# A six-layer decoder with cross-attention networks behind it: the loop over layers written out, waits for constants

## What was changed

The loops of the five engines over the first five layers become loops of the program that writes the instructions, so that each layer's instructions stand one behind the other, and every count that is waited for is a constant. The waits that stood apart become ordinary waits ahead of the instruction that needs them, and the semaphore that only they incremented is gone. The order of the work on each engine, the tiles and the sizes stay.

```diff
-def wait_apart(engine, semaphore, n, passed):
-    engine.wait_ge(semaphore, n)
-    engine.sem_inc(passed, 1)
...
-            with sp.Fori(0, LAYERS - 1) as l:
+            for l in range(LAYERS - 1):
                 seg = body_segment(l)
-                wait_apart(sp, scores_ready, 2 * seg.pair(10), waits_passed)
+                sp.wait_ge(scores_ready, 2 * seg.pair(10))
                 load_self(sp, l + 1)
...
             def pair_turn(seg, s, j):
-                wait_apart(pe, probs_ready, seg.pair(s) * 2 + j + 1, waits_passed)
+                pe.wait_ge(probs_ready, seg.pair(s) * 2 + j + 1)
                 if j == 0:
                     for taken in turned_taken:
                         if not isinstance(seg.pair(s), int) or seg.pair(s) > 0:
-                            wait_apart(pe, taken, seg.pair(s), waits_passed)
+                            pe.wait_ge(taken, seg.pair(s))
...
-            with pe.Fori(0, LAYERS - 1) as l:
+            for l in range(LAYERS - 1):
                 steps(body_segment(l))
             steps(last_segment(), final=True)
...
-                wait_apart(dve, scores_ready, seg.pair(s) * 2 + j + 1, waits_passed)
+                dve.wait_ge(scores_ready, seg.pair(s) * 2 + j + 1)
...
-                wait_apart(dve, bn_ready, n + 1, waits_passed)
+                dve.wait_ge(bn_ready, n + 1)
...
-                wait_apart(pool, inv_ready, seg.pair(s) * 2 + j + 1, waits_passed)
+                pool.wait_ge(inv_ready, seg.pair(s) * 2 + j + 1)
...
-                wait_apart(pool, proj_taken, n_filler + 1, waits_passed)
+                pool.wait_ge(proj_taken, n_filler + 1)
...
```

More of the change, by code:

```diff
@@ L399, in decoder_kernel @@
         bias_added = sem("bias_added")
-        waits_passed = sem("waits_passed")
         E = {n: sem("e_" + n) for n in SIGNALLED}
@@ L468, in _ @@
                              ).then_inc(e_loaded, 16)
-            with sp.Fori(0, LAYERS - 1) as l:
+            for l in range(LAYERS - 1):
                 seg = body_segment(l)
-                wait_apart(sp, scores_ready, 2 * seg.pair(10), waits_passed)
+                sp.wait_ge(scores_ready, 2 * seg.pair(10))
                 load_self(sp, l + 1)
-                wait_apart(sp, scores_ready, 2 * seg.pair(41), waits_passed)
-                wait_apart(sp, bias_added, seg.adds_before + B, waits_passed)
+                sp.wait_ge(scores_ready, 2 * seg.pair(41))
+                sp.wait_ge(bias_added, seg.adds_before + B)
                 load_attw(sp, l + 1)
-                wait_apart(sp, scores_ready, 2 * seg.pair(73), waits_passed)
-                wait_apart(sp, bias_added, seg.adds_before + NORMS, waits_passed)
+                sp.wait_ge(scores_ready, 2 * seg.pair(73))
+                sp.wait_ge(bias_added, seg.adds_before + NORMS)
                 load_mlp(sp, l + 1)
@@ L880, in _ @@
             steps(seg)
-            with act.Fori(0, LAYERS - 1) as l:
+            for l in range(LAYERS - 1):
                 steps(body_segment(l))
@@ L1136, in _ @@
             steps(seg)
-            with dve.Fori(0, LAYERS - 1) as l:
+            for l in range(LAYERS - 1):
                 steps(body_segment(l))
@@ L1235, in _ @@
             steps(seg)
-            with pool.Fori(0, LAYERS - 1) as l:
+            for l in range(LAYERS - 1):
                 steps(body_segment(l))
```

## The computation

```python
# x (4, 256, 128), ctx (4, 256, 64); L = 6 layers, H = 16 heads of D = 64, FF = 512
def _mha(s, t, kv_w, q_w, o_w, o_b, mask):
    k, v = jnp.split(s @ kv_w, 2, axis=-1)
    q = t @ q_w
    k, v, q = (_heads(k), _heads(v), _heads(q))
    scores = jnp.einsum('bhqd,bhkd->bhqk', q, k) * D ** (-0.5)
    scores = jnp.where(mask[:, None] == 0, jnp.float32(-1000000000.0), scores)
    attn = jax.nn.softmax(scores, axis=-1)
    o = jnp.einsum('bhqk,bhkd->bhqd', attn, v)
    ...
    return o @ o_w + o_b

def step(t, p):                                   # one of 6 layers, scanned
    tn = _ln(t, norm_g, norm_b)
    t = _mha(tn, tn, skv, sq, sow, sob, tgt_mask) + t
    tn = _ln(t, norm_g, norm_b)
    t = _mha(src, tn, ckv, cq, cow, cob, src_mask) + t
    tn = _ln(t, pg, pb)
    t = t + (jax.nn.relu(tn @ w1 + b1) @ w2 + b2)
    return (t, None)
out, _ = jax.lax.scan(step, tgt, stacked)
...
# then three networks of single-head cross-attention on ctx, with a residual;
# the second one takes its softmax over queries and ends in a layer norm
```

## The kernel as it stood

| | before |
|---|---|
| time, median of 3 runs (lowest to highest) | 1806.38 us (1805.8 to 1810.73) |
| the profiled execution: time, span | 1802.59 us, 1800.8 us |
| TensorE busy with matmuls (PE) | 1702.9 us, 95% |
| its weight loads (PEld) | 1338.2 us, 74% |
| VectorE (DVE) | 1401.0 us, 78% |
| ScalarE (ACT) | 1323.9 us, 74% |
| GpSimd (POOL) | 948.0 us, 53% |
| mean granted TensorE clock | 0.983 |
| instruction queues q8 and q14 | 2.80 MB and 1.25 MB |

### Its profile

How to read it: one execution, slowest core, us unless ns; L and a number is a source line. 1 busy time by engine, 2 the same in 40 slices (tenths; PEclk the granted TensorE clock), 3 DMA queues, 4 the chain that set the end, 5 groups by cost and what they waited for, 6 DMA issues and landing times.

```text
span 1800.8 us, 59091 instructions
## 1 busy us (share of the span) xinstructions
PE 1702.9 (95%) x18680; PEld 1338.2 (74%) x18680; DVE 1401.0 (78%) x5605; ACT 1323.9 (74%) x4530; POOL 948.0 (53%) x1933
## 2 busy tenths in 40 slices
PE   3999999999999999999999999999999999999985
PEld 2777777777777877777777777777777777777764
DVE  5888887778888778888878887868888878877754
ACT  2677787777778777777777777767778777787853
POOL 2455565555565554556544565545556555555522
PEclk8999999999999999999999999999999999999997
DMA  7100100010010010020010010010010000000000
GB/s 181 37 3 2 50 3 2 18 37 3 3 50 2 2 53 2 2 51 2 2 53 3 2 50 3 2 53 2 2 50 3 2 17 2 2 2 2 2 1 12
DMA packets 52980, 34.69 MB, mean 19 GB/s; under 512 B 21553, under 2 KB 50097, under 8 KB 51889
## 3 DMA queue, kind: packets, MB, share of 16 engines
q1 hardware_dynamic: 52656, 30.64, 6.2%
HBM read 30.11 MB, written 0.52 MB: 17 GB/s over the span
## 4 chain that ended last, share of the span: by engine, by line
PE 80%; DVE 8%; ACT 6%; issue 5%; POOL 1%; DMA 0%; DVEq 0%; ACTq 0%; SPq 0%; POOLq 0%
PE proj L571 18%; PE scores L509 16%; PE turned L549 12%; PE q_ps L534 10%; PE out_ps L590 8%; PE proj L615 5%; ACT probs L774 4%; PE proj L644 3%; PE proj L639 2%; DVE scores L895 2%; PE proj L606 2%; DVE q_lo L916 1%; ACT q_hi L793 1%; DVE min_u L895 1%; PE proj L624 1%
## 5 line engine op out<-in xcount | busy, mean ns | idle before, releaser
L1150 POOL TENSOR_SCALAR probs<-probs,row_inv 128x256 f32<-128x256 f32 x1536 | 738.9, 494 | 733.2 <-DVE row_inv L905 730.8
L774 ACT ACTIVATE probs<-scores,min_u 128x256 f32<-128x256 f32 x1536 | 718.3, 479 | 257.1 <-DVE min_u L895 252.2
L895 DVE CUSTOM_DVE_ANT_0 scores<-scores,neg_self 128x256 f32<-128x256 f32 x768 | 307.0, 451 | 81.2 <-PE scores L509 77.5
L895 DVE CUSTOM_DVE_ANT_0 scores<-scores,neg_cross 128x256 f32<-128x256 f32 x768 | 304.2, 454 | 49.3 <-PE scores L509 46.4
L774 ACT ACTIVATION_READ_ACCUMULATOR probs<-scores,min_u 128x1 f32 x1536 | 321.8, 210 | 0.0
L549 PE MATMUL turned<-ident,probs 64*128 64x64 f32 x6144 | 285.6, 230 | 10.1 <-POOL probs L1150 8.3
L549 PEld LDWEIGHTS turned<-ident,probs 64*128 64x128 f32 x6144 | 228.6, 139 | 61.2 <-issue 14.2
L910 DVE COPY probsT<-turned 128x512 f32<-128x512 f32 x384 | 261.1, 680 | 2.3 <-PE turned L549 2.3
L916 DVE TENSOR_TENSOR q_lo<-q_ps,q_hi 128x256 fp32r<-128x256 f32 (+1 forms) x384 | 213.2, 555 | 62.0 <-ACT q_hi L793 46.9
L782 ACT ACTIVATE probsT<-turned 128x512 f32<-128x512 f32 x384 | 237.7, 619 | 0.0
L895 DVE DVE_READ_ACCUMULATOR2_ANT min_u<- 128x1 f32 x1536 | 217.0, 141 | 0.0
(11 more groups left out here) (182 smaller groups left out, 3289.9 us busy)
## 6 DMA issues: line engine op xcount, KB each, us to landing
w_qkv<-in_sa_kv SPq DMA_DIRECT2D x6, 1024.0 KB, 6.1
w_qkv<-in_sa_q SPq DMA_DIRECT2D x6, 512.0 KB, 3.7
w_o<-in_sa_ow SPq DMA_DIRECT2D x6, 512.0 KB, 4.1
cw<-in_ca_qT SPq DMA_DIRECT2D x6, 512.0 KB, 6.3
cw<-in_ca_ow SPq DMA_DIRECT2D x6, 512.0 KB, 7.2
cw<-in_ca_kvT SPq DMA_DIRECT2D x24, 128.0 KB, 4.4
w_up<-in_ff_w SPq DMA_DIRECT2D x6, 256.0 KB, 2.8
w_down<-in_ff_w SPq DMA_DIRECT2D x6, 256.0 KB, 3.2
```

The costliest lines, as they stand in the source:

```text
L774: e = nc.scalar.activation(probs[:, slot, r, :], scores[:, score_bank(s, j), r, :], ACT.Exp, bias=min_u[:, slot, r:r + 1], scale=-1.0, acc ...
L895: d = nc.vector.tensor_tensor_reduce(out=scores[:, score_bank(s, j), r, :], in0=scores[:, score_bank(s, j), r, :], in1=neg_cross[:, b, :] ...
L1150: g = nc.gpsimd.tensor_scalar(probs[:, slot, r, :], probs[:, slot, r, :], row_inv[:, slot, r:r + 1], 1.0, ALU.mult, ALU.mult)
```

## Measured

Run time went down by 1.8%.

| | before | after |
|---|---|---|
| time, median (lowest to highest) | 1806.09 us (1804.38 to 1810.73) | 1774.78 us (1772.91 to 1776.47) |
| ratio, with its 95% interval | | 0.9822 [0.9802, 0.9843] |
| the profiled execution: time, span | 1802.59 us, 1800.8 us | 1776.47 us, 1774.6 us |
| instructions in the profile | 59091 | 51825 |
| PE busy, DVE busy | 1702.9 us, 1401.0 us | 1697.2 us, 1424.4 us |

The medians lie 31.3 us apart, the two profiled spans 26.2 us: the profiled execution of before was quicker than all the timed ones of its kernel (1802.59 against 1804.38 us or more), that of after the slowest of its own. What follows splits up the 26.2 us. VectorE's busy time is up by 23.4 us though it has the same 5605 instructions: the shifts of the variance, for one, take 0.42 us in the median where they took 0.17.

A forecast was written before the change was run, and what follows sets the result against it. The prediction took TensorE to bound the kernel in the loop, busy 38.5 to 40 us of every 40. Its terms, 13.0 + 10.8 + 9 = 32.8 us off 1806.4, gave about 1774 us, range 1762 to 1788.

The forecast's parts named there:

- The jump, 13.0 us of standstill: At the loop's four returns TensorE stands still 3.3 us each, waiting for nothing the profile shows; removing this gains 13.0 us.
- The clock behind it, put at 10.8 us: Behind each standstill the granted clock averages 0.92 over 40 us; a round loses 2.70 us, four times, 10.8 us.
- the 2.70 us of one return: From first scores to first fold, a loop round takes 43.60 us where layer six takes 40.90.
- Waits in cross-attention, put at 9 us: Cross-attention in five layers: if TensorE's extra idle time all came from waits, 18 us; half counted, 9 us.
- the step from TensorE's idle time to the waits: In cross-attention TensorE idles 1.5 us of 40 in the loop, 0.5 in layer six; half the difference laid to waits.
- The reading that waits on registers cost TensorE nothing in self-attention: In self-attention the 2.70 us are no more than the clock's loss, 3.2 us, so register waits seem to cost nothing.
- The waits that stood apart, put at nothing for want of a price: Layer six has these separate waits too, so nothing there prices them; the prediction adds nothing.
- The way to the other side, 1842 us by new standstills in the straight code: Straight code arrives late: two standstills in each of five layers cost 60 us against 24 saved; slower given 0.04.
- The sum: Gain predicted for the whole kernel: 13.0 + 10.8 + 9 = 32.8 us, taken from 1806.4 us.

## Looking back

### Why the prediction came out right, and which of its terms did not

The main cause of the gain is the loop's jump back. At each of four returns of the loop TensorE stood still for 3.1 to 3.4 us while the code at the loop's head was fetched: in each standstill one packet of 16 KB on its instruction queue started 0.4 to 0.6 us after its last matmul and took 0.9 to 1.1 us. The fetches of other engines, packets of 8 KB on another queue, began within the same standstills, and behind three of the four TensorE went on at a lower clock, 0.85, 0.83 and 0.69 over 10 us. Of the 26.2 us between the two profiled spans (the medians lie 31.3 us apart) 19.6 are gained in the four stretches that hold a return. With the jumps taken out and all counts left in registers the kernel took 1782.8 us against 1805.3, 22.5 us less; with the jumps kept but announced to the engines it took 1791.9 us, TensorE's standstills of 3 us were gone, and its jump lasted 0.35 to 0.39 us instead of 4.24 to 4.42.

- **The jump, 13.0 us of standstill.** Predicted from four gaps of TensorE's scores that waited for nothing in the profile. Right: none of the gaps is left. The prediction left open what the engine did in them; the packet on the instruction queue in each standstill, and the run with announced jumps, in which TensorE's jump was over after 0.35 to 0.39 us and no standstill followed, show that it was a fetch of code. It doesn't fill the standstill: the packet takes 0.9 to 1.1 of the 3.1 to 3.4 us, and TensorE goes on only 1.7 to 1.8 us after its end.
- **The clock behind it, put at 10.8 us.** Right in kind, too large: the 2.70 us of one return, the last, were taken four times. The granted clock in the 10 us behind the four standstills was 0.85, 1.00, 0.83 and 0.69, a loss of 6.3 us. The one of 1.00 followed a standstill of 3.25 us, the shortest one, of 3.14 us, was followed by 0.85, so the length alone doesn't tell. A window for each of the four returns would have shown it ahead.
- **Waits in cross-attention, put at 9 us.** The size was near the 7.3 us that the five layers gained, but by luck: the step from TensorE's idle time to the waits was wrong. That idle time in a 40 us window of cross-attention went from 1.5 to 1.6 us, and layer six still had 0.6 us, so the gap between them didn't come from the waits. The reading that waits on registers cost TensorE nothing in self-attention holds only for a part of it: from the first add to the residual to the second the layers gained nothing, but from the second to the fourth, still in self-attention, five of them were 4.2 us shorter with constants, and 1.4 us with registers. What the layers gained comes from the register instructions that worked out the counts: written out with constants, and with the waits still apart, the five layers were 10.9 us shorter in all; written out with registers, 1.3 us. About half of the 10.9 us hangs on TensorE (5.0 us when TensorE alone had constants, 5.6 us when all the others had).
- **The waits that stood apart, put at nothing for want of a price.** Borne out in the time: with them kept and the rest changed the kernel took 1772.5 us, ratio 0.9817 [0.98, 0.9833], against 0.9822 [0.9802, 0.9843] with the change.
- **The way to the other side, 1842 us by new standstills in the straight code.** It did not happen: written out, the stretch from layer to layer takes 14.02 us each time, like the one in the kernel before that had no jump, at 14.05 us.

The sum was 32.8 us, the medians lie 31.3 us apart, and that they are so close is partly luck. Against the two profiled executions, 26.2 us apart, the sum is 6.6 us too large: 4.5 us in the clock's term, 1.7 us in that of the waits, and 2.2 us that the networks at the end took longer, less 1.4 us gained ahead of the first layer's adds and in layer six and 0.3 us more at the returns. The 2.2 us are no loss of the change: from the last add to the end the one profiled execution of before took 60.8 us and those of the six other kernels 62.4 to 63.0 us, with the same work there; over the last 31 us the granted clock was 0.75 in before and 0.67 or 0.68 in the others. So the rows of before come from an execution whose end was at least 1.6 us shorter than in any other profile; the rest of the 5.1 us between the two differences lies between executions and is not explained.

The prediction saw TensorE's jump alone, and the others' jumps lay beside it. With only TensorE written out the kernel still took 1799.2 us, since ScalarE, VectorE and GpSimd stopped at their own jumps for 2.5 to 6.3 us and TensorE waited for ScalarE's copy; with only TensorE looping it took 1797.9 us. So taking away one part alone gave 5.7 or 7.4 us, mostly from constants within the layers, and written out on all engines, with the waits left apart, the kernel gained 32.8 us.

### What to carry to other kernels

Look for a gap of the busiest engine at the loop's return that waits for nothing in the profile, look whether the same code written out elsewhere lacks it, and read the clock behind every return, not behind one. If the code is to be written out, do it on every engine: here TensorE's jump alone, or those of the other four together, kept the loss at the returns, or nearly all of it (1.1 us less than before, and 1.3 us more, where 19.6 us are to be had). Where the code has to stay a loop, announcing the jump gave 13.4 us here, where writing the loops out gave 31.3 to 32.8.

### What the runs showed of the hardware

- A jump back to the head of a long loop stopped TensorE for 3.1 to 3.4 us with all engines looping and for 2.8 to 3.9 us when it looped alone; VectorE stopped for 3.9 to 6.3 us when TensorE alone didn't loop. The other four engines were never taken one by one.
- The fetch itself, 16 KB for TensorE, took 0.9 to 1.5 us of such a standstill; TensorE went on 1.5 to 1.8 us after its end.
- The record of TensorE's jump lasted 4.24 to 4.42 us where it was taken and all engines looped, 3.85 to 4.89 us where TensorE looped alone, and 0.35 to 0.39 us where it had been announced; where it wasn't taken, 0.08 or 0.09 us.
- The second of the four returns, of the run with TensorE alone looping as of the run with TensorE alone written out, was the longest: 20.27 and 21.31 us between adds, against 18.09 us before. TensorE stood still longest there, for 3.9 and 4.5 us, and the granted clock of the next 10 us was the lowest of the four, 0.74 and 0.69. Why the standstill was longer there is open.
- A standstill of 3.1 to 3.4 us was followed by a granted clock from 0.69 to 1.00 over the next 10 us; the runs don't show what decides it.
- With the jumps announced, leaving the loop, where the jump isn't taken, cost something: 1.4 us more between adds, and layer six behind it took 1.9 us more. What the engines did in these pauses is open.
